# Expert stage's entry: the order of loads, transposes and a last half unit's work

## What was changed

SyncE loads the weights of two tiles, then tokens of group 0, the third weights, tokens of group 1, and the other four weights; before, it loaded all seven weights and then the two groups. TensorE carries out values and sums of unit 15's second half ahead of the first two transposes, where before it was behind them. VectorE normalises both halves of unit 15 ahead of splitting the first two tiles, where before it was behind.

```diff
@@ sync, body
                     if half == 0 and u == NU // 2 - 1:
-                        for par in range(2):
-                            sp.wait_ge(pool_scat[par], 128 * 4)
-                        load_group(0)
-                        load_group(1)
+                        first_tiles()
@@ sync, first_weights
                 for i in range(2):
                     sp.wait_ge(sp_ls[i], 32 * ((E - EARLY) // 2))
-                for t in range(NB):
+                load_w1(0, ex[0])
+                load_w1(1, ex[1])
+
+            def first_tiles():
+
+                for par in range(2):
+                    sp.wait_ge(pool_scat[par], 128 * 4)
+                load_group(0)
+                load_w1(2, ex[2])
+                load_group(1)
+                for t in range(3, NB):
                     load_w1(t, ex[t])
@@ vector
             key_add(NU // 2 - 1, 7, 2)
+            finish_unit(NU // 2 - 1)
             for t in range(2):
                 tok_high(t)
                 tok_low(t)
-            finish_unit(NU // 2 - 1)
@@ tensor
             pe.wait_ge(dve_max, 8 * (NU // 2 - 1) + LEAD + 8)
+            values(NU - 1, 3, 1, NU // 2)
+            sums(NU // 2 - 1, 1, False, 0)
             tok_T(0)
             tok_T(1)
-            values(NU - 1, 3, 1, NU // 2)
-            sums(NU // 2 - 1, 1, False, 0)
             hidden(0)
```

## What the kernel has to compute

```python
xn = layernorm(x)
kv = xn @ Wkv_down.T
attn = softmax(q @ k.T * 32 ** -0.5)            # per batch and head, 256 x 256
expert = mod(floor(xn @ wr + br), 8)             # one expert per token
y = relu(xn @ W1[expert] + b1[expert]) @ W2[expert] + b2[expert]
out = x + (attn @ v) @ Wo.T + y
```

## Where the time went without the edit

| what | value |
|---|---|
| time, median of 3 runs | 500.51 us (499.54 to 500.56) |
| span of the profiled execution | 497.2 us |
| PE busy | 452.1 us (91%) |
| DVE busy | 415.7 us (84%) |
| POOL busy | 377.8 us (76%) |
| ACT busy | 345.8 us (70%) |
| DMA packets | 86.74 MB, mean 174 GB/s |

### One profiled run, no edit

How to read it: one execution, slowest core, us unless ns; L and a number is a source line. 1 busy time by engine, 2 the same in 40 slices (tenths; PEclk the granted TensorE clock), 3 DMA queues, 4 the chain that set the end, 5 groups by cost and what they waited for, 6 DMA issues and landing times.

```text
span 497.2 us, 15095 instructions
## 1 busy us (share of the span) xinstructions
PE 452.1 (91%) x4992; PEld 320.2 (64%) x4992; DVE 415.7 (84%) x883; ACT 345.8 (70%) x861; POOL 377.8 (76%) x399
## 2 busy tenths in 40 slices
PE   0868879999989899979999999997999999999996
PEld 0446445666646556558999999984666657656554
DVE  5997986888899998866888888885898898898985
ACT  3786466787777778757777777765787577677774
POOL 4864387888988988835777777776798888988973
PEclk9875799999999999998999999999999999999999
DMA  7992924466565778697888988845475556755522
GB/s 217 357 241 94 275 71 97 107 140 126 162 179 123 201 224 263 175 243 189 248 266 257 274 257 263 256 134 102 92 152 125 144 114 141 147 128 116 113 79 89
DMA packets 82826, 86.74 MB, mean 174 GB/s; under 512 B 10608, under 2 KB 66384, under 8 KB 82768
## 3 DMA queue, kind: packets, MB, share of 16 engines
q1 hardware_dynamic: 78672, 77.60, 57.8%
q0 software_dynamic: 4096, 8.40, 7.2%
HBM read 38.61 MB, written 22.04 MB: 122 GB/s over the span
## 4 chain that ended last, share of the span: by engine, by line
PE 32%; POOL 22%; issue 16%; DVE 15%; DMA 6%; ACT 4%; SPq 3%; POOLq 1%; ACTq 0%; DVEq 0%
POOL padd L604 12%; PE psum L1268 6%; PE psum L1303 6%; POOL xsort L622 5%; PE psum L1287 5%; DVE negm L1005 5%; POOL padd L657 5%; DMA stk<-mT 4%; PE psum L1345 4%; PE psum L1318 3%; PE psum L1216 2%; SPq L325 2%; DVE padd L890 2%; PE psum L1217 2%; PE psum L1218 2%
## 5 line engine op out<-in xcount | busy, mean ns | idle before, releaser
L739 ACT ACTIVATE prob<-psum 128x512 f32<-128x512 f32 x256 | 150.0, 592 | 91.1 <-PE psum L1287 90.4
L1005 DVE TENSOR_REDUCE negm<-psum 128x2 f16<-128x512 f32 x256 | 170.3, 681 | 41.2 <-PE psum L1268 39.9
L657 POOL TENSOR_TENSOR padd<-prob 128x512 f32<-128x512 f32 x104 | 126.3, 1215 | 34.0 <-ACT prob L739 27.4
L1268 PE MATMUL psum<-stk 96*128 96x256 f16 x512 | 101.6, 281 | 11.8 <-DVE negm L1005 11.5
L604 POOL TENSOR_TENSOR padd<-xTl,padd 128x512 f16<-128x512 f32 x71 | 82.3, 1159 | 35.8 <-DVE padd L1115 35.8
L1287 PE MATMUL psum<-stk 97*128 97x256 f16 x512 | 97.3, 274 | 6.0 <-DMA stk<-mT 3.9
L809 ACT ACTIVATE xTl<-psum,xn_all 128x128 f32<-128x128 f32 x284 | 81.2, 368 | 27.1 <-POOL padd L604 20.5
L622 POOL DMA_INDIRECT xsort<-xn_all,pos x64 | 69.4, 1085 | 14.1 <-issue 13.5
L1268 PEld LDWEIGHTS psum<-stk 96*128 96x128 f16 x512 | 42.6, 99 | 53.0 <-DVE negm L1005 27.8
L637 POOL DMA_INDIRECT xn_all<-ysort,pos x64 | 65.8, 1029 | 12.9 <-issue 6.5
L1303 PE MATMUL psum<-prob,vt 128*32 128x256 f32 x1024 | 69.0, 387 | 0.0
(11 more groups left out here) (166 smaller groups left out, 881.7 us busy)
## 6 DMA issues: line engine op xcount, KB each, us to landing
stk<-split SPq DMA_DIRECT2D x192, 128.0 KB
xn_all<-wsplit SPq DMA_DIRECT2D x71, 258.0 KB, 4.4
xsort<-oT SPq DMA_DIRECT2D x9, 512.0 KB, 4.4
xTh<-xsort SPq DMA_DIRECT2D x18, 256.0 KB, 4.2
ysort<-xTh SPq DMA_DIRECT2D x18, 256.0 KB, 3.8
out<-acc SPq DMA_DIRECT2D x15, 256.0 KB
acc<-x SPq DMA_DIRECT2D x3, 1024.0 KB, 9.0
xn_all<-W SPq DMA_DIRECT2D x12, 256.0 KB, 3.8
```

What stands on the lines that cost most here:

```text
L657: nc.gpsimd.tensor_tensor(padd[:, bb, hs], prob[:, bb, hs, 0, :], prob[:, bb, hs, 1, :], ALU.add).then_inc(pool_add, 1)
L739: nc.scalar.activation(prob[:, bb, h, :, :].rearrange("p a c -> p (a c)"), bank[st_bank(u, n)], ACT.Exp, scale=SCALE).then_inc(act_exp, 1)
L1005: V.tensor_reduce(negm[:, k % 2, col:col + 2], bank[n % 2].rearrange("p (a c) -> p a c", a=2), AX.X, ALU.max, negate=True).then_inc(dve_ma ...
L1268: ins = mm(bank[n % 2][:, qc * T:(qc + 1) * T], stk[0:96, s, 1, h, t0 + qc * P:t0 + (qc + 1) * P], stk[0:96, s, 0, h, t0:t0 + T], start=Tr ...
```

## Expected

The prediction put the seam on the path that sets the end, with GpSimd pacing the following tiles. The first hidden tile 1.8 us sooner, plus a third of 0.7 us for the clock, gave 2.0 us: 498.5 us, range 497.3 to 499.8 us.

## Timing with the edit

Change in run time: -0.44%.

The changed kernel takes 497.82 us (median of 20 runs, 494.93 to 500.65) and the kernel before 500.5 us (median of 20 runs beside them, 496.92 to 503.03). The ratio is 0.9956, with a 95% interval of 0.9938 to 0.9973: faster by 0.44%, or 2.2 us (1.4 to 3.1 us, the interval times 500.5 us); the two medians as they stand differ by 2.7 us, inside that interval. The profiled execution after has a span of 496.9 us against 497.2 us, only 0.3 us less. Two single executions can't be compared by their spans here: the changed kernel stands 0.4 us later already when the seam begins. So the traces are compared from a fixed event, the start of GpSimd's last add of unit 15 (215.86 us before, 216.27 us after).

What follows compares the result with a forecast made beforehand.

Steps and rivals of the forecast that it cites:

- the tokens would land some microseconds before 220 us: At the seam: tokens issued behind two weight loads, not seven, land early, where the first transposes had waited 3.04 us.
- values and sums would fill the idle time: TensorE at the seam: values and sums of the last half unit run in the 220 to 222 us gap, ending near 220.5 us.
- a chain ahead of the first split: VectorE: normalisation, 1.3 us, precedes the split, near 221.8 us; first hidden tile near 222.4 us, not 224.2, 1.8 us gained.
- The clock, taken as a third of 0.7 us: TensorE, first hidden tile: if the clock stays full instead of 0.50, 0.7 us less; a third of that was counted.
- The danger that weights, or the W2 blocks: Third to fifth hidden tile or first output waits for weights; time ends near 501.8 us; slower given chance 0.05.
- the order leaves the last byte where it was: Load queue at the seam: the reason given for thinking little of the weight-wait danger, which would end near 501.8 us.
- the seam's gain reaches the end in full: After the seam: 1.8 us lies on the path that sets the end, since transfers, tiles and later units follow in order.
- 2.0 us forecast: Whole kernel: predicted gain from the earlier first hidden tile and a third of the clock term, to 498.5 us.

## Afterwards

### Why the prediction held, and which of its terms were off

The main cause of the measured 2.2 us (1.4 to 3.1 us) is that the first sorted tokens are no longer issued behind seven weight loads, so that TensorE's wait of 3.04 us for them is gone. Before, they were issued at 215.43 us and TensorE waited until 222.06 us; after, they were issued at 213.55 us behind two weight loads and nothing waited. With the load order changed alone, GpSimd, which paces the expert tiles, started tile 0 4.08 us sooner than before (7.46 us after its last add of unit 15, not 11.54 us); with the orders on TensorE and VectorE changed alone, 1.21 us sooner; with both, 2.36 us. So the two halves work on the same wait and don't add up: behind late tokens the reordering covers part of it, behind early ones it takes 1.72 us back. This is read from the traces; the times of the halves alone, 0.9979 of before (0.9941 to 1.0017) with the loads alone and 0.9967 (0.9934 to 1.0) with the orders alone, don't tell them apart. The Trainium skill, page "DMA: Bandwidth & Descriptors", section "Queues, rings and completion order", says that each DMA engine consumes the descriptors of one issuer's queue in ring order; the traces agree, as the tokens landed 6.5 us after their issue behind seven weight loads and 4.3 us after it behind two. Counted from GpSimd's last add they landed about 4.5 us sooner, half of it by that shorter way and half (2.3 us) by the earlier issue.

Point by point:

- That the tokens would land some microseconds before 220 us and no longer be waited for: right. They landed near 217.9 us (213.55 + 4.3), and with the load order alone TensorE transposed them at 218.70 us.
- That values and sums would fill the idle time and end near 220.5 us: 220.88 us, in an execution that stood 0.4 us later.
- That the normalisation would become a chain ahead of the first split, 1.3 us long, and the first hidden tile (the first product with W1) start 1.8 us sooner: right, the chain took 1.29 us and the gain was 1.73 us. But the chain was not weighed against leaving the old order. It costs 1.72 us at tile 0 (9.18 against 7.46 us with TensorE and VectorE left as before) and 1.71 us at tile 5 where nothing else held the tiles (16.76 against 15.05 us, with the last two W2 blocks loaded early in both). So the reordering, counted as part of the gain, is a loss behind early tokens. The orders of the two engines were not changed apart; by the rows the transposes end at 221.26 us and VectorE's split starts at 222.15 us, so an estimate gives VectorE's order 0.9 us of the loss and TensorE's the rest.
- The clock, taken as a third of 0.7 us: this term was sized too small. The granted clock was 0.50 in the first hidden tile before and 1.00 after, and the way from the first hidden product to GpSimd's start on tile 0 fell from 3.18 to 2.55 us, 0.63 us; it was 3.15 us at half clock with the orders alone, and 2.56 us at full clock with the load order alone. TensorE had stood idle 3.04 us before, and after the change at most 1.65 us at a stretch. The longest pause doesn't decide it, though: with the orders alone TensorE paused 1.43 and 0.69 us, and the clock fell to 0.50 once more. The Trainium skill, page "TensorE: Matmul & The Clock Gate", section "What's actually happening", knows two clocks only, 1.2 and 2.4 GHz; the rows agree, as whole stretches stand at 1.00 or 0.50, and the 0.69 of 223 to 224 us before lies between one of each.
- The danger that weights, or the W2 blocks (the weights of each expert's second product), would be waited for: named, and held unlikely because "the order leaves the last byte where it was". That step failed in part. The W2 loads did stay behind the same loads as before, and the tiles moved towards them. In one of two traces of the changed kernel the first output waited for the last W2 block until 228.25 us, GpSimd took 1.78 and 1.73 us for tiles 3 and 4 instead of 1.52 us, and 0.46 us was lost. With the load order alone, whose tiles come 1.7 us sooner, the wait was 1.53 us and swallowed nearly all of that lead; with the last two W2 blocks also loaded right behind the first seven weights, it was gone, and that kernel took 0.9921 of before (0.9892 to 0.9951).
- That the seam's gain reaches the end in full: not shown for one execution. At the last expert tile 1.54 us of the first trace's 2.36 us were left, and in a second pair of traces of the same two kernels 3.36 us. The 71 tiles slip by some tenths at a time, at places that differ between executions; in three of them TensorE waits up to 0.4 us for nothing that the trace shows, so their cause is open. Behind the tiles the first trace of the changed kernel lost 0.8 us more against the one before, with TensorE's clock lower once (0.83 over 340 to 350 us, against 1.00); the second trace of the kernel before has such a stretch too (0.87), so it doesn't belong to the change.

In the first pair of traces the two terms that were off, 0.4 us more from the clock and 0.46 us lost to W2, nearly cancel, and 1.90 us are left at tile 5. That 2.0 us forecast and 2.2 us measured lie so close is still luck in part: in the second pair nothing was lost to W2 and tile 5 gained 2.76 us, and the interval of the measured gain is 1.4 to 3.1 us.

### What to carry to other kernels

A load pays for those that its engine issued ahead of it (here 6.5 us to landing behind seven, 4.3 us behind two, and 1.9 us of later issue), so sort the loads by when their first reader needs them, and count the bytes ahead of the one that is waited for. When that load comes early, look at the reordering made to cover its lateness once more: here the cover cost 1.7 us when it was no longer needed. A gain at the entry of a stage ends at the next load that did not move; find it before the gain is summed, and move it too.

### What the runs showed of the hardware that was not expected

TensorE's granted clock fell only after work had begun again. Before the change it was still 1.00 from 220 to 222 us, with the engine idle, still 1.00 in the first microsecond of work, and at the half level from 224 to 226 us, with the engine busy all the time:

```profile
222.00:223.00 1.00, 0.94 (x14) 0.62 (x18) 0.57 (x3) 0.00 (x0) 0.00 (x0) 1.00 1.13 221
223.00:224.00 1.00, 1.00 (x20) 0.26 (x8) 0.83 (x4) 0.00 (x0) 0.00 (x0) 0.69 1.14 246
...
225.00:226.00 1.00, 1.00 (x11) 0.94 (x9) 0.49 (x2) 0.45 (x3) 0.00 (x0) 0.50 1.09 165
```

The price of an idle stretch is so paid by the work behind it, here 0.6 us on the first tile. And the same pause, at the start of unit 17, was followed by a lower clock in one trace of the kernel before (a pause of 1.95 us, and 0.87 over 340 to 350 us) and not in the other (2.19 us, and 1.00). So the length of the pause alone doesn't tell whether the clock falls.
